# Attention over 1024-token windows: inverse row sums spread by transfers through memory, halves of k and q split on GpSimd

**Profile.** The page is one execution under the profiler, slowest core; times in us unless marked ns, Lnnn a source line. Parts: engine busy times, 40 slices in busy tenths (PEclk is TensorE's granted clock), DMA queues, the critical chain, the costliest instruction groups (busy, mean ns, idle before and its releaser), DMA issues. The chain is left out here.

```text
span 5129.7 us, 120330 instructions
## 1 busy us (share of the span) xinstructions
PE 4788.7 (93%) x46382; PEld 3137.7 (61%) x46382; DVE 4148.9 (81%) x6648; ACT 4061.9 (79%) x6972; POOL 1014.2 (20%) x575
## 2 busy tenths in 40 slices
PE   2899999988999999999999999999999999999953
PEld 1677777755666666666666666666666666666633
DVE  5788888866888888888888888888888888888833
ACT  0677777766888888888888888888888888888854
POOL 0455555550110110111111111111111011011100
PEclk9999999998999999999999999999999999999976
DMA  6566666641111111111111111111111111111158
GB/s 228 137 167 160 158 158 160 166 112 44 48 37 43 47 38 45 43 39 48 40 42 44 42 44 41 42 48 36 42 48 38 42 47 38 46 42 40 34 243 365
DMA packets 213599, 421.55 MB, mean 82 GB/s; under 512 B 58800, under 2 KB 126896, under 8 KB 210352
## 3 DMA queue, kind: packets, MB, share of 16 engines
q1 hardware_dynamic: 195632, 359.84, 25.5%
q10 hardware_dynamic: 16400, 28.38, 1.5%
q0 software_dynamic: 1008, 25.69, 1.2%
HBM read 131.14 MB, written 77.07 MB: 41 GB/s over the span
## 5 line engine op out<-in xcount | busy, mean ns | idle before, releaser
L1120 DVE CUSTOM_DVE_ANT_0 g_score<-g_s_ps,gbias 128x1024 f32<-128x1024 f32 x1568 | 1918.8, 1224 | 568.2 <-PE g_s_ps L969 424.9
L1071 ACT ACTIVATE g_probs<-g_score,row_min 128x1024 f32<-128x1024 f32 x1568 | 1801.6, 1149 | 298.0 <-DVE row_min L1120 293.5
L953 PEld LDWEIGHTS g_t_ps<-ident,g_probs 128*128 128x128 f32 x12544 | 1453.4, 141 | 377.5 <-issue 70.0
L953 PE MATMUL g_t_ps<-ident,g_probs 128*128 128x128 f32 x12544 | 1649.6, 274 | 16.1 <-DVE g_probs_t L1130 13.5
L1053 ACT ACTIVATE g_probs_t<-g_t_ps 128x512 f32<-128x512 f32 x1568 | 932.8, 595 | 236.1 <-PE g_t_ps L953 230.0
L1130 DVE COPY g_probs_t<-g_t_ps 128x512 f32<-128x512 f32 x1568 | 1075.9, 686 | 3.1 <-PE g_t_ps L953 3.1
L969 PE MATMUL g_s_ps<-g_kstack,g_qstack 128*128 128x512 f16 x3136 | 942.0, 382 | 11.1 <-DMA g_qstack<-g_ql 10.5
L996 PE MATMUL g_o_ps<-g_probs_t,g_vals 128*32 128x256 f32 x12544 | 839.0, 385 | 0.0
L969 PEld LDWEIGHTS g_s_ps<-g_kstack,g_qstack 128*128 128x128 f16 x3136 | 243.1, 98 | 665.5 <-issue 421.7
L996 PEld LDWEIGHTS g_o_ps<-g_probs_t,g_vals 128*32 128x32 f32 x12544 | 327.5, 109 | 267.5 <-issue 123.7
L1162 POOL TENSOR_SCALAR inv_wide<-g_row_inv 128x512 f32<-128x512 f32 x98 | 146.5, 1495 | 1496.8 <-DVE g_row_inv L1147 1496.8
(11 more groups left out here) (139 smaller groups left out, 5723.8 us busy)
## 6 DMA issues: line engine op xcount, KB each, us to landing
stack<-parts SPq DMA_DIRECT2D x1024, 98.0 KB
chunk<-in_x SPq DMA_DIRECT2D x49, 512.0 KB, 8.3
strip<-in_x SPq DMA_DIRECT2D x32, 784.0 KB, 8.2
net<-done_strip SPq DMA_DIRECT2D x32, 784.0 KB, 4.4
tokens<-net SPq DMA_DIRECT2D x49, 512.0 KB, 4.0
g_kstack<-g_kh SPq DMA_DIRECT2D x392, 64.0 KB, 2.0
g_kstack<-g_kl SPq DMA_DIRECT2D x392, 64.0 KB, 2.0
g_qstack<-g_qh SPq DMA_DIRECT2D x392, 64.0 KB, 2.0
```

Source lines behind the costliest of these rows:

```text
L953: mm = t.transpose(t_ps[:, k, m * P:(m + 1) * P], probs[:, b, at:at + P], c["ident"][:, :])
L1071: a.activation(probs[:, b, :], score[:, b, :], ACT.Exp, bias=row_min[:, b:b + 1], scale=-1.0, accum_out=row_sum[:, p, s:s + 1]).then_inc(e ...
L1120: v_.tensor_tensor_reduce(score[:, b, :], s_ps[:, b, :], c["gbias"][:, h, at:at + GW, :].rearrange("p r c -> p (r c)"), 1.0, 3.0e38, ALU.a ...
```

**Starting point.**

| | before |
|---|---|
| time, median of 3 runs | 5128.8 us (5122.3 to 5129.02) |
| profiled execution, its own time | 5131.29 us |
| profiled execution, span | 5129.7 us |
| PE busy | 4788.7 us (93%) |
| DVE busy | 4148.9 us (81%) |
| ACT busy | 4061.9 us (79%) |
| POOL busy | 1014.2 us (20%) |
| granted TensorE clock, mean | 0.978 |

**Computes.**

```python
def mha(x, qkv_w, proj_w, proj_b, rel_table, rel_idx):
    ...
    attn = jnp.einsum('bhnd,bhmd->bhnm', q, k) * hd ** 0.5
    bias = rel_table[rel_idx.reshape(-1)].reshape(N, N, NUM_HEAD).transpose(2, 0, 1)
    attn = jax.nn.softmax(attn + bias[None], axis=-1)
    out = jnp.einsum('bhnm,bhmd->bhnd', attn, v).transpose(0, 2, 1, 3).reshape(B, N, D)
    return out @ proj_w.T + proj_b

def tblock(x, ...):
    net = mha(x, qkv_w, proj_w, proj_b, rel_table, rel_idx) + x
    net = layernorm(net, ln_g, ln_b)
    shortcut = net
    net = net @ fc1_w.T + fc1_b
    net = net @ fc2_w.T + fc2_b
    return net + shortcut
```

**Modification.** The turns r leave TensorE. In their place VectorE transposes the inverse row sums in 32x32 squares, four transfers write them to DRAM (`inverses`), four more read them back with each row repeated on 32 partitions (`inv_all`), and VectorE multiplies `o_ps` with `inv_all` directly; the ScalarE copy `att_raw` and the GpSimd spreading `inv_wide` are gone. `o_ps` is now freed by VectorE's multiplication. For k and q, ScalarE copies the product unrounded to `kq`, and GpSimd makes the high part (a copy to 16 bits) and the low part (a subtraction), which ScalarE and VectorE made from the PSUM bank before; the bank is freed by ScalarE's copy. 16 turns are left instead of 18, and they stand in every second step. On the queue the transfers of the inverses of half 0 stand behind those of k, and the second store of a window behind those of q.

```diff
-GRID_TURNS = [("var", 0, -1, 0), ("w", 0, 1, 0), ("y", 0, -1, 0), ("w", 1, 1, 0), ("k", 0, 1, 0),
-              ("k", 1, 1, 0), ("v", 0, 1, 0), ("r", 1, -1, 0), ("pj", 1, -1, 0), ("cz", 1, -1, 0),
-              ("var", 1, -1, 0), ("y", 1, -1, 0), ("q", 0, 1, 0), ("q", 1, 1, 0), ("v", 1, 1, 0),
-              ("r", 0, 0, 0), ("pj", 0, 0, 0), ("cz", 0, 0, 0)]
-TURN_STEPS = [1, 2, 3, 5, 7, 9, 11, 12, 13, 15, 17, 19, 21, 23, 25, 26, 27, 29]
+GRID_TURNS = [("w", 0, 1, 0), ("var", 0, -1, 0), ("w", 1, 1, 0), ("y", 0, -1, 0), ("k", 0, 1, 0),
+              ("pj", 1, -1, 0), ("k", 1, 1, 0), ("cz", 1, -1, 0), ("q", 0, 1, 0), ("var", 1, -1, 0),
+              ("q", 1, 1, 0), ("y", 1, -1, 0), ("v", 0, 1, 0), ("pj", 0, 0, 0), ("cz", 0, 0, 0), ("v", 1, 1, 0)]
+TURN_STEPS = range(1, 32, 2)
...
-    row_inv = sb("g_row_inv", [P, 2, UNITS // 2])
-    inv_wide = sb("inv_wide", [P, QT // 2, P])
-    att_raw = sb("att_raw", [P, HALF])
+    row_inv = sb("g_row_inv", [P, 2, SQUARE])
+    inv_t = sb("g_inv_t", [P, 2, SQUARE])
+    inv_all = sb("g_inv_all", [P, HALF])
+    kq = sb("g_kq", [P, HALF])
...
+    INV_STEP = [UNITS // 2 + 2, 2]
+    INV_BLOCKS = P // SQUARE
+    def split_count(kind, half, v):
+        return v * 4 + (2 if kind == "q" else 0) + half + 1
...
+            def inverse(v, half):
+                n = count(v, half)
+                sp.wait_ge(inv_turned, n)
+                for b in range(INV_BLOCKS):
+                    dst = bass.AP(inverses.tensor, half * (UNITS // 2) * P + b * SQUARE, [[P, UNITS // 2], [1, SQUARE]])
+                    sp.dma_start(dst, inv_t[b * SQUARE:b * SQUARE + UNITS // 2, half, :]).then_inc(inv_out, 16)
+                sp.wait_ge(inv_out, 16 * INV_BLOCKS * n)
+                if positive(n - 1):
+                    sp.wait_ge(taken["r"], n - 1)
+                for h in range(NH):
+                    src = bass.AP(inverses.tensor, half * (UNITS // 2) * P + h * P, [[0, HD], [NH * P, QT // 2], [1, P]])
+                    sp.dma_start(inv_all[HD * h:HD * (h + 1), :].rearrange("p (t q) -> p t q", q=P), src
+                                 ).then_inc(inv_in, 16)
             def body(w, wh, p):
                 if there(w - 1, NWIN):
+                    inverse(w - 1, 1)
                     store(w - 1, 0)
                 if there(w + 1, NWIN):
-                    sp.wait_ge(taken["k"], count(w + 1, 1))
+                    sp.wait_ge(split_done, split_count("k", 1, w + 1))
                     restack(sp, kstack[1 - p], kh, kl, slice(0, GT), K_COPIES, k_stacked)
+                if there(w, NWIN):
+                    inverse(w, 0)
+                if there(w + 1, NWIN):
+                    sp.wait_ge(split_done, split_count("q", 1, w + 1))
+                    restack(sp, qstack[1 - p], qh, ql, slice(0, GT), Q_COPIES, q_stacked)
                 if there(w - 1, NWIN):
                     store(w - 1, 1)
-                if there(w + 1, NWIN):
-                    sp.wait_ge(taken["q"], count(w + 1, 1))
-                    restack(sp, qstack[1 - p], qh, ql, slice(0, GT), Q_COPIES, q_stacked)
                 if there(w + 2, NWIN):
                     load(w + 2)
...
-                elif kind == "r":
-                    t.wait_ge(widened, count(v, half))
-                    for n in range(QT // 2):
-                        mm = t.transpose(m_ps[:, n * P:(n + 1) * P], inv_wide[:, n, :], c["ident"][:, :])
...
-                                t.wait_ge(att_copied, v * 2 + g // 2)
+                                t.wait_ge(taken["r"], v * 2 + g // 2)
...
-                    hi = kh if kind == "k" else qh
-                    if half == 0 and positive(v):
-                        a.wait_ge(k_stacked if kind == "k" else q_stacked, v * RESTACK)
+                    n = split_count(kind, half, v)
+                    if positive(n - 1):
+                        a.wait_ge(split_done, n - 1)
                     a.wait_ge(made[kind], count(v, half))
-                    a.activation(hi[:, half * HALF:(half + 1) * HALF], m_ps[:, :], ACT.Copy).then_inc(high_made[kind], 1)
+                    a.activation(kq[:, :], m_ps[:, :], ACT.Copy).then_inc(taken[kind], 1)
...
-                    for half in range(2):
-                        v = w - half
-                        if s == O_DONE[half] and there(v, NWIN):
-                            n = count(v, half)
-                            a.wait_ge(group_done, n * (GPW // 2))
-                            if positive(n - 1):
-                                a.wait_ge(taken["r"], n - 1)
-                            a.activation(att_raw[:, :], o_ps[:, :], ACT.Copy).then_inc(att_copied, 1)
...
-                if kind in ("k", "q"):
-                    hi, lo = (kh, kl) if kind == "k" else (qh, ql)
-                    cols = slice(half * HALF, (half + 1) * HALF)
-                    v_.wait_ge(high_made[kind], n)
-                    v_.tensor_tensor(lo[:, cols], m_ps[:, :], hi[:, cols], ALU.subtract).then_inc(taken[kind], 1)
-                elif kind == "r":
-                    v_.wait_ge(made["r"], n)
-                    v_.wait_ge(att_copied, n)
+                if kind == "r":
+                    v_.wait_ge(group_done, n * (GPW // 2))
+                    v_.wait_ge(inv_in, 16 * NH * n)
                     if positive(n - 1):
                         v_.wait_ge(made["pj"], n - 1)
-                    v_.tensor_tensor(att[:, :], m_ps[:, :], att_raw[:, :], ALU.mult).then_inc(taken["r"], 1)
+                    v_.tensor_tensor(att[:, :], o_ps[:, :], inv_all[:, :], ALU.mult).then_inc(taken["r"], 1)
...
-                        if kind != "r":
-                            read_bank(kind, half, at, p)
-                    for _, kind, half, at in turns_at(w, s):
-                        if kind == "r":
-                            read_bank(kind, half, at, p)
+                        read_bank(kind, half, at, p)
                     for half in range(2):
-                        if s == (UNITS // 2 + 2, 2)[half] and there(w - half, NWIN):
+                        if s == O_DONE[half] and there(w - half, NWIN):
+                            read_bank("r", half, w - half, p)
+                        if s == INV_STEP[half] and there(w - half, NWIN):
                             v = w - half
+                            n = count(v, half)
                             pr = 1 - p if half else p
                             v_.wait_ge(exp_done, v * UNITS + (half + 1) * UNITS // 2)
-                            if positive(v):
-                                v_.wait_ge(widened, 2 * v + half - 1)
-                            v_.reciprocal(row_inv[:, half, :],
+                            if positive(n - 2):
+                                v_.wait_ge(inv_turned, n - 2)
+                                v_.wait_ge(inv_out, 16 * INV_BLOCKS * (n - 2))
+                            v_.reciprocal(row_inv[:, half, 0:UNITS // 2],
                                           row_sum[:, pr, half * UNITS // 2:(half + 1) * UNITS // 2]).then_inc(inverted, 1)
+                            v_.wait_ge(inverted, n)
+                            v_.transpose(inv_t[:, half, :], row_inv[:, half, :]).then_inc(inv_turned, 1)
+            v_.wait_ge(cleared, 1)
...
-            def widen(v, half):
-                n = count(v, half)
-                g.wait_ge(inverted, n)
-                if positive(n - 1):
-                    g.wait_ge(made["r"], n - 1)
-                g.nop(nofuse=True)
-                inv = row_inv[:, half, :].rearrange("p (q h) -> p q h", h=NH)
-                g.tensor_scalar(inv_wide[:, :, :].rearrange("p q (h d) -> p q h d", h=NH), spread(inv, 3, HD),
-                                1.0, None, ALU.mult).then_inc(widened, 1)
+            def split(kind, half, v):
+                n = split_count(kind, half, v)
+                hi, lo = (kh, kl) if kind == "k" else (qh, ql)
+                cols = slice(half * HALF, (half + 1) * HALF)
+                g.wait_ge(taken[kind], count(v, half))
+                if half == 0 and positive(v):
+                    g.wait_ge(k_stacked if kind == "k" else q_stacked, v * RESTACK)
+                g.tensor_copy(hi[:, cols], kq[:, :]).then_inc(high_made, 1)
+                g.wait_ge(high_made, n)
+                g.tensor_tensor(lo[:, cols], kq[:, :], hi[:, cols], ALU.subtract).then_inc(split_done, 1)
...
-                    widen(w - 1, 1)
                     finish(w - 1, 0)
+                if there(w + 1, NWIN):
+                    split("k", 0, w + 1)
+                    split("k", 1, w + 1)
                 if there(w, NWIN):
                     g.wait_ge(taken["w"], count(w, 1))
@@ -1182,11 +1196,13 @@
                     g.nop(nofuse=True)
                     g.tensor_scalar(res[:, :], win[p][:, :], c["proj_b"]["g"][:, 0:1], None,
                                     ALU.add).then_inc(res_made, 1)
+                if there(w + 1, NWIN):
+                    split("q", 0, w + 1)
```

(22 more changed lines are left out.)

**Forecast.** TensorE was taken to bound the attention stage (busy 3156 of 3200 us); 5129 - 50 (work) - 16 - 20 (waits) + 8 (fill and drain) = 5051, taken as 5058 us for imperfect return, range 5015 to 5110.

**Effect.** Run time went down by 2.6%.

| | before | after |
|---|---|---|
| time, median (range) | 5125.66 us (5122.3 to 5129.02) | 4993.45 us (4989.35 to 4997.02) |
| ratio | | 0.9742, 95% interval 0.9730 to 0.9753 |
| span of the profiled execution | 5129.7 us | 4994.7 us |
| PE / DVE / ACT / POOL busy | 4788.7 / 4148.9 / 4061.9 / 1014.2 us | 4698.4 / 4049.3 / 4013.5 / 1214.2 us |

The kernel became 132 us (2.6%) faster. All of it lies in the grid stage. The next two rows are the score products in the trace of before and of after (durations min/median/max, first and last start, forms).

What follows compares the result with a forecast made beforehand.

Steps and rivals of the forecast that it cites:

- the waits: TensorE's attention-stage waits: 16 us ahead of the inverse row sums' transposes, about 20 us ahead of token transposes and MLP product.
- imperfect return: Allowance on the whole sum: the forecast was set at 5058 us where the terms gave 5051.
- The removed work: Four transposes per half window spreading inverse row sums leave TensorE: 64 us for 98 halves, some overlapped, counted as 50.
- GpSimd for the parts of k and q: Eight added GpSimd operations per window, about 13 us of 76; relief of VectorE and ScalarE counts only where they delayed TensorE.
- Filling and draining the stage: At the attention stage's start and end, splits and transfers lie bare: about 8 us longer.
- The way in which it would have turned out slower: Inverses land after step 25, stopping VectorE and TensorE; 1.5 us late per half window gives about 5200 us; slower 0.12.

**Why the prediction had the direction right and the size too small.**

The kernel became 132 us faster; 71 us had been forecast, with 5015 us as the lower bound, and 4993 us was measured. The mechanism was right: TensorE set the pace of the attention stage, and everything came from work and waits taken off it. One term of the sum, the waits, was much too small.

**Main cause of the gain.** Between the first and the last score product 135.0 us went, 2.76 us per window. It splits into three parts: the transposes that TensorE no longer makes (with the same number of transposes put back alone the kernel took 5036.9 us, so 43.5 us), the even spacing of the remaining turns (with the old order of turns put back alone, 5053.6 us, so 60.2 us), and the waits ahead of the removed turns (0.32 us each by start times, 98 times, 31 us). 43.5 + 60.2 + 31 is 135 us. The waits were not tried by themselves, but with the old order the changed kernel was still 72.6 us faster than the kernel before, which leaves 29 us for them beside the 43.5.

**The step that failed: the size of the waits.** The prediction took TensorE's waits from the idle column of the lines view and counted 36 us: 16 ahead of the transposes of the inverse row sums, and 20 ahead of the token transposes and the last MLP product. (The 20 are those of 42 windows; all 49 would have made 24.) By start times the same waits, with one ahead of the probability transposes that the prediction left out, come to 91 us (31 and about 60). That last wait lies behind the only step without a turn and without a product with v, in which TensorE runs ahead of VectorE; even spacing takes it away as it does the crowded turns. The idle column is short because a matmul's record reaches past the point at which its successor may start. Eight transposes are recorded with 1.04 us, yet undisturbed the next product starts 0.87 us after them; so the first 0.17 us of a wait behind them does not show. A token transpose of the kernel before that started 1.31 us after the eight was 0.44 us late, and its row says 0.27; a transpose of the inverses 1.19 us after was 0.32 us late; its row says nothing, and the idle column holds 0.16 us for each such turn. That less work for ScalarE and VectorE does not remove the waits was shown by putting the old order back with all of that relief kept: the kernel became 60.2 us slower; the idle column of that run holds 0.74 us per window, its start times about 1.23, and 49 x 1.23 is 60 us. With the turns spread in the kernel before, without any relief, the idle time ahead of the token transposes and the MLP product was gone too. What that alone is worth could not be measured, as the transposes of the inverses left in it brought new waits and the fastest such order took 5112.7 us; an estimate from another of these runs, which took 5179.1 us, is 55 us.

With the sizes that the runs showed, the prediction's own sum comes out: from the measured 5126, 5126 - 43.5 - 31 - 60 + 3 is 4994 us. The 7 us that it took off for imperfect return went the wrong way.

The Trainium skill, "Perfetto Trace Analysis", section "Tensor Engine Instruction (MATMUL, LD_WEIGHTS)", says that the profiler gives a matmul an end time which it estimates from the instruction's size. This trace agrees: the 1.04 us stand in the rows whether the next product comes after 0.87 or after 1.31 us.

**The removed work** was put at 50 us, between the 64 us of busy time and an unmeasured overlap, and measured 43.5. The start-to-start distance of four transposes, 0.44 us, was in the trace before and gives 98 x 0.44 = 43 us.

**GpSimd for the parts of k and q** was given no value, since VectorE had room on average. With the split alone put back on ScalarE and VectorE the kernel took 5011.9 us, 18.4 us more: in the evenly spaced order a VectorE subtraction, one step ahead of ScalarE's two activations for a turn, made one transposition per window 0.46 us late, where the changed kernel has it 0.14 us late. Average room says little about one step. The 18 us are no fourth part of the 135: without GpSimd's help the even spacing pays less than 60 us. The price on GpSimd had been bounded by 1.57 us per operation; the copies took 0.61 us and the subtractions 1.17.

The Trainium skill, "GPSIMD Engine Reference", section "Engine selection", calls GpSimd about half as fast as VectorE for elementwise operations with two inputs. The traces agree roughly: 1.17 us on GpSimd, which reads a copy of the product in SBUF, and 0.68 us on VectorE, which reads it in PSUM, for this subtraction.

**Filling and draining the stage** was put at 8 us more. The first score came as long after the first token transposes as before (34 us in both traces), and from the last score to the end it took 3.4 us more.

**The way in which it would have turned out slower**, the inverses arriving after VectorE needs them, did not happen in steady running: seven steps were enough, and some 7 us of them were left over in the half that stands behind k's transfers, 9 in the other. VectorE waited for inverses once in the whole stage, 2.2 us in the last window.

**What to carry to other kernels.**

On the engine that sets the pace, read a wait from the distance of starts against an undisturbed instance of the same pair, not from the idle column, which for matmuls loses the tail of the record before. Where several products share one PSUM bank, give each turn a step in which its reader is not yet busy with the turn before, and leave no step in which the engine that sets the pace runs ahead of the readers only to wait in the next; removing two turns of 18 was worth more for the evenly spaced order that it allowed (60 us) than for their own work (43.5 us). A turn right behind one whose bank two engines read, one after the other, costs a whole step: 1.96 us here.

**What was not expected of the hardware.**

After a wait of TensorE of 2.67 us at the start of a window, its granted clock was 0.50, the lower of its two levels (1.2 GHz), in a run with turns spread alone: eight transposes took 1.91 us from first start to last end instead of 1.04, and the score pair 1.03 us instead of 0.59. Before the wait and from 3058 us on it was 1.00.

```profile
3053.68 1.03 PE L969 MATMUL g_s_ps<-g_kstack,g_qstack 128*128 128x512 f16 x2 [2.67 <-DMA g_qstack<-g_ql]
...
3054.51 1.91 PE L953 MATMUL g_t_ps<-ident,g_probs 128*128 128x128 f32 x8
```

A wait of 1.79 us once per window in another of those runs did the same in 17 windows and not in the others. After the one that ended at 3050.94 the clock stayed at 1.00; after the one that ended at 3204.00 it was 0.50 (windows view):

```profile
3204.80:3208.10 3.30, 3.30 (x23) 1.75 (x16) 1.16 (x2) 0.00 (x0) 0.00 (x0) 0.50 0.00 0
```

A window with such a fall took 78.2 us and one without 76.5, so a long wait can cost more than its length. In the six runs without such waits of TensorE, the kernel before and the changed kernel among them, the clock stayed at 1.00 from the second window of the stage to the last but one.
